# Rings for the weight preparation of an 8-core attention and feed-forward kernel: five half blocks converted in place, three for the scales, two for the probabilities

**Trace summary.** How to read it: one execution, slowest core, us unless ns; L and a number is a source line. 1 busy time by engine, 2 the same in 40 slices (tenths; PEclk the granted TensorE clock), 3 DMA queues, 4 the chain that set the end, 5 groups by cost and what they waited for, 6 DMA issues and landing times.

```text
span 1650.3 us, 29035 instructions; the slowest of 8 cores (1641.8 to 1650.3 us)
## 1 busy us (share of the span) xinstructions
PE 1573.0 (95%) x8816; PEld 764.6 (46%) x8816; DVE 1007.5 (61%) x1833; ACT 778.1 (47%) x1333; POOL 605.2 (37%) x692
## 2 busy tenths in 40 slices
PE   5999999999999999999989999999999999899997
PEld 2454455555554444444444444544444444444444
DVE  3775633546766756867786465764475653954658
ACT  4572404534443442435365454554454554544545
POOL 0000000004786876877525334144332353143340
PEclk9999999999999999999999999999999999999999
DMA  7693200215676785756557000600006000330004
GB/s 238 199 268 87 93 1 5 74 52 146 204 214 196 193 238 155 202 162 186 162 175 253 1 27 26 205 1 1 26 27 204 1 26 1 114 117 1 26 26 154
DMA packets 65477, 185.15 MB, mean 112 GB/s; under 512 B 14512, under 2 KB 14896, under 8 KB 65328
## 3 DMA queue, kind: packets, MB, share of 16 engines
q1 hardware_dynamic: 36144, 108.66, 20.1%
q0 software_dynamic: 24576, 57.87, 12.9%
q10 hardware_dynamic: 4608, 16.78, 3.2%
HBM read 136.17 MB, written 48.23 MB: 112 GB/s over the span
## 4 chain that ended last, share of the span: by engine, by line
PE 68%; DVE 13%; issue 7%; DMA 6%; ACT 3%; POOL 2%; DVEq 1%; SPq 0%; ACTq 0%; POOLq 0%
PE PQf L794 11%; PE AV L712 9%; PE AV L640 6%; PE PQf L815 6%; PE PQf L675 6%; PE AV L794 6%; PE AV L675 5%; DMA sct<-scT 3%; PE AV L815 3%; PE AV L770 2%; PE PQf L665 2%; PE AV L665 2%; DVE xr L1082 2%; PE PQf L593 2%; DVE bn L874 2%
## 5 line engine op out<-in xcount | busy, mean ns | idle before, releaser
L712 PE MATMUL AV<-RK,ptr 128*128 128x512 bf16 x1056 | 254.3, 383 | 2.1 <-ACT xr L1283 2.1
L554 POOL TENSOR_TENSOR gTA<-yA 128x512 bf16<-128x512 f32 x96 | 102.1, 1067 | 328.6 <-ACT yA L1241 328.5
L1275 ACT COPY ptr<-PT 128x512 bf16<-128x512 bf16 (+3 forms) x144 | 78.9, 548 | 274.9 <-PE PT L701 274.5
L483 POOL DMA_DIRECT2D qwt<-qwT x96 | 58.6, 610 | 391.4 <-PE AV L712 391.4
L554 POOL TENSOR_TENSOR gTB<-xr 128x512 bf16<-128x512 f32 x96 | 122.0, 1281 | 96.1 <-DVE xr L1073 91.2
L529 POOL TENSOR_TENSOR tw<-tw,sct 128x512 f32<-128x512 f32 x96 | 128.2, 1335 | 58.7 <-DMA sct<-scT 51.7
L712 PEld LDWEIGHTS AV<-RK,ptr 128*128 128x128 bf16 x1056 | 98.0, 99 | 96.2 <-issue 6.1
L1073 DVE TENSOR_SCALAR xr<-PQf,b1c 128x512 f32<-128x512 f32 x64 | 47.5, 743 | 132.0 <-PE PQf L794 131.9
L675 PE MATMUL PQf<-RK,qT 128*128 128x512 bf16 (+2 forms) x528 | 122.7, 375 | 0.9 <-DVE qT L970 0.9
L794 PE MATMUL PQf<-hTbB,RK 128*128 128x512 bf16 x512 | 120.9, 379 | 0.0
L794 PE MATMUL PQf<-hTbA,RK 128*128 128x512 bf16 x512 | 119.6, 379 | 0.0
(11 more groups left out here) (198 smaller groups left out, 2985.6 us busy)
## 6 DMA issues: line engine op xcount, KB each, us to landing
qwt<-qwT POOLq DMA_DIRECT2D x96, 256.0 KB, 4.7
sct<-scT POOLq DMA_DIRECT2D x96, 256.0 KB, 5.6
xr<-x ACTq DMA_DIRECT2D x32, 512.0 KB, 5.2
xr<-x SPq DMA_DIRECT2D x32, 512.0 KB, 5.5
x2s<-xr SPq DMA_DIRECT2D x32, 512.0 KB, 4.6
h0s<-x2nT SPq DMA_DIRECT2D x32, 256.0 KB, 5.2
xtD<-x2s SPq DMA_DIRECT2D x16, 512.0 KB, 4.9
out<-hTfA SPq DMA_DIRECT2D x16, 512.0 KB, 5.1
```

The source lines that it names most:

```text
L554: g.tensor_tensor(out=sl(gT[e], m, 512), in0=ya, in1=ya, op=ALU.mult).then_inc(g_sq, 1)
L712: mm = t.matmul(AV1[:, h * 512:(h + 1) * 512], lhsT=ptr[:, (k % 2) * 512 + b * 128:(k % 2) * 512 + (b + 1) * 128], rhs=val(c, b, h), start ...
L1275: a.copy(out=ptr[:, (k % 2) * 512:(k % 2) * 512 + w * 128], in_=PT[y % 2][:, 0:w * 128]).then_inc(a_pt, 1)
```

**Old kernel.**

| | before |
|---|---|
| time, median of 3 | 1649.29 us (1649.13 to 1651.81) |
| profiled execution, its own time | 1651.86 us |
| span of its slowest core (core 5) | 1650.3 us |
| spans of the eight cores | 1641.8 to 1650.3 us |
| mean granted TensorE clock | 0.993 to 0.998 |
| PE busy | 1573.0 us (95%) |
| DVE busy | 1007.5 us (61%) |
| ACT busy | 778.1 us (47%) |
| POOL busy | 605.2 us (37%) |
| GpSimd converts one unit, mean of 96 | 688 ns |
| GpSimd multiplies one unit by its scales, mean of 96 | 1335 ns |
| chain that ended last | PE 68%, DVE 13%, issue 7%, DMA 6%, ACT 3%, POOL 2% |
| of it, waits for the landing of scales | 3% |

**Computes.**

```python
x = x + layernorm(attention(layernorm(x), Wq, Wk, Wv, Wo))      # causal, one head of 1024
x = x + layernorm(ffn(layernorm(x), qweights, scales, biases, lora_a, lora_b))

def dequant(q, scale):                      # q: int32 values 0..15, 6 x 1024 x 1024
    return (q / 7.5 - 1.0) * repeat(scale, 16, axis=1)

def linear(x, q, scale, bias, la, lb):      # one of six layers
    return x @ dequant(q, scale).T + bias + (x @ la.T) @ lb.T

def ffn(h):
    for blk in range(3):
        y = gelu(layernorm(linear(h, 2 * blk)))
        h = linear(y, 2 * blk + 1) + h
    return h
```

**Patch.** The integers and the converted values of a unit now share one place: the conversion writes over its own input. There are five such places (before: two for the integers and three for the converted values) and three for the scales (before: two). To make room the probabilities have two places of 512 values and not four. GpSimd's order of work changes with it: after the multiply of unit u it issues the scales of unit u + 3, then waits until VectorE is done with unit u - 3, then issues the integers of unit u + 2. The store of block k - 2 stands at the end of the first unit of block k; before, the store of block k - 1 stood inside the second unit of block k.

```diff
-        d_qw = [sem("d_qw%d" % i) for i in range(2)]
-        d_sc = [sem("d_sc%d" % i) for i in range(2)]
+        d_qw = [sem("d_qw%d" % i) for i in range(5)]
+        d_sc = [sem("d_sc%d" % i) for i in range(3)]
...
-            [("qwt", 1024, I32), ("tw0", 512, F32), ("tw1", 512, F32), ("sct", 1024, F32), ("wst0", 1024, BF16), ("wst1", 1024, BF16)],
+            [("qwt", 2048, I32)],
+            [("twt", 2048, F32), ("sct", 1024, F32), ("wst0", 1024, BF16), ("wst1", 1024, BF16)],
...
-            [("qT", 4096, BF16), ("pr", 2048, BF16), ("ptr", 1024, BF16), ("x2n", 1024, BF16)])
+            [("qT", 4096, BF16), ("pr", 1024, BF16), ("sct2", 512, F32), ("ptr", 1024, BF16), ("x2n", 1024, BF16)])
...
-        TW = (tw0, tw1, tw2)
+        QW = [qwt[:, i * 512:(i + 1) * 512] for i in range(4)] + [qwt4[:]]
+        TW = [twt[:, i * 512:(i + 1) * 512] for i in range(4)] + [twt4[:]]
+        SC = [sct[:, 0:512], sct[:, 512:1024], sct2[:]]
...
@@ GpSimd @@
-                for h in range(2):
-                    load_q(0, h)
-                    load_s(0, h)
+                NU = 2 * NL * NJ
+                for u in range(2):
+                    load_q(u)
+                    load_s(u)
                 load_lab(0)
                 load_lab(1)
+                load_q(2)
+                load_s(2)
+                load_q(3)
+                load_q(4)
                 for k in range(NL * NJ):
                     for h in range(2):
                         u = 2 * k + h
-                        th = TW[u % 3][:]
-                        if u >= 3:
+                        g.wait_ge(d_qw[u % 5], 16 * (u // 5 + 1))
+                        g.tensor_scalar(out=TW[u % 5], in0=QW[u % 5], scalar1=1.0 / 7.5, scalar2=-1.0, op0=ALU.mult,
+                                        op1=ALU.add).then_inc(g_tw, 1)
+                        g.wait_ge(d_sc[u % 3], 16 * (u // 3 + 1))
+                        g.wait_ge(g_tw, 2 * u + 1)
+                        g.tensor_tensor(out=TW[u % 5], in0=TW[u % 5], in1=SC[u % 3], op=ALU.mult).then_inc(g_tw, 1)
+                        if u + 3 < NU:
+                            g.wait_ge(g_tw, 2 * u + 2)
+                            load_s(u + 3)
+                        if 5 <= u + 2 < NU:
                             k3, h3 = divmod(u - 3, 2)
                             if not centred(k3):
                                 g.wait_ge(v_pq, pq_lw[k3, h3] + 1)
                             elif h3:
                                 g.wait_ge(v_ws, k3 + 1)
                             else:
                                 g.wait_ge(v_cen, ncen[k3] + 1)
-                        g.wait_ge(d_qw[h], 16 * (k + 1))
-                        g.tensor_scalar(out=th, in0=sl(qwt, h, 512), scalar1=1.0 / 7.5, scalar2=-1.0, op0=ALU.mult,
-                                        op1=ALU.add).then_inc(g_tw, 1)
-                        if k and h and k <= STORED:
-                            store_w(k - 1)
-                        g.wait_ge(d_sc[h], 16 * (k + 1))
-                        g.wait_ge(g_tw, 2 * u + 1)
-                        g.tensor_tensor(out=th, in0=th, in1=sl(sct, h, 512), op=ALU.mult).then_inc(g_tw, 1)
-                        if k + 1 < NL * NJ:
-                            load_q(k + 1, h)
-                            g.wait_ge(g_tw, 2 * u + 2)
-                            load_s(k + 1, h)
+                            load_q(u + 2)
+                        if k >= 2 and h == 0 and k - 2 < STORED:
+                            store_w(k - 2)
...
@@ TensorE, turn_p @@
-                        mm = t.transpose(sl(bank, b, 128), pr[:, (k % 4) * 512 + b * 128:(k % 4) * 512 + (b + 1) * 128],
+                        mm = t.transpose(sl(bank, b, 128), pr[:, (k % 2) * 512 + b * 128:(k % 2) * 512 + (b + 1) * 128],
...
@@ ScalarE @@
-                        if k >= 4:
-                            a.wait_ge(p_pt, pt_p[k - 4] + 1)
-                        a.activation(out=pr[:, (k % 4) * 512:(k % 4) * 512 + w * 128],
+                        if k >= 2:
+                            a.wait_ge(p_pt, pt_p[k - 2] + 1)
+                        a.activation(out=pr[:, (k % 2) * 512:(k % 2) * 512 + w * 128],
```

More of the change, by code:

```diff
@@ L268, in build @@
         RK = [RK0] + [EO(nc.sbuf_tensor("RK%d" % c, [128, 8192], BF16)) for c in range(1, NG - 1)]
-        hTbA, hTbB, qwt, tw0, tw1, sct, wst0, wst1, RK7 = views(
+        hTbA, hTbB, qwt, twt, sct, wst0, wst1, RK7 = views(
             [("hTbA", 4096, BF16), ("hTbB", 4096, BF16)],
-            [("qwt", 1024, I32), ("tw0", 512, F32), ("tw1", 512, F32), ("sct", 1024, F32), ("wst0", 1024, BF16), ("wst1", 1024, BF16)],
+            [("qwt", 2048, I32)],
+            [("twt", 2048, F32), ("sct", 1024, F32), ("wst0", 1024, BF16), ("wst1", 1024, BF16)],
             [("RK7", 8192, BF16)])
@@ L281, in build @@
             [("SR", 9 * 512, F32)])
-        wst, b1row, gTA, gTB, qT, pr, ptr, x2n = views(
+        wst, b1row, gTA, gTB, qT, pr, sct2, ptr, x2n = views(
             [("wst", 4096, F32)], [("b1row", 3072, F32)], [("gTA", 4096, BF16), ("gTB", 4096, BF16)],
-            [("qT", 4096, BF16), ("pr", 2048, BF16), ("ptr", 1024, BF16), ("x2n", 1024, BF16)])
+            [("qT", 4096, BF16), ("pr", 1024, BF16), ("sct2", 512, F32), ("ptr", 1024, BF16), ("x2n", 1024, BF16)])
         loB, xtB, xr = views([("loB", 4096, BF16), ("xtB", 2048, F32)], [("xr", 4096, F32)])
@@ L288, in build @@
                                    [("x2nT", 2048, BF16)])
-        lab, tw2, qS, maskn, rsum, mx, xtD = views(
-            [("lab", 1536, BF16), ("tw2", 512, F32), ("qS", 1024, BF16), ("maskn", 128, BF16),
+        labq, qwt4, lab, twt4, qS, maskn, rsum, mx, xtD = views(
+            [("labq", 1536, BF16), ("qwt4", 512, I32)],
+            [("lab", 1536, BF16), ("twt4", 512, F32), ("qS", 1024, BF16), ("maskn", 128, BF16),
              ("rsum", 8 * NJ, F32), ("mx", 2 * NJ, F32)],
@@ L480, in _, with load_q, load_s @@
             def _(g):
-                def load_q(k, h):
+                def load_q(u):
+                    k, h = divmod(u, 2)
                     l, j = layer(k), k % NJ
-                    g.dma_start(out=sl(qwt, h, 512), in_=qwT_h[l, j * 128:(j + 1) * 128, h * 512:(h + 1) * 512]
-                                ).then_inc(d_qw[h], 16)
-                def load_s(k, h):
+                    g.dma_start(out=QW[u % 5], in_=qwT_h[l, j * 128:(j + 1) * 128, h * 512:(h + 1) * 512]
+                                ).then_inc(d_qw[u % 5], 16)
+                def load_s(u):
+                    k, h = divmod(u, 2)
                     l, j = layer(k), k % NJ
-                    g.dma_start(out=sl(sct, h, 512), in_=scT_h[l, j * 8:(j + 1) * 8, h * 512:(h + 1) * 512]
-                                .unsqueeze(1).broadcast_to([8, 16, 512])).then_inc(d_sc[h], 16)
+                    g.dma_start(out=SC[u % 3], in_=scT_h[l, j * 8:(j + 1) * 8, h * 512:(h + 1) * 512]
+                                .unsqueeze(1).broadcast_to([8, 16, 512])).then_inc(d_sc[u % 3], 16)
                 def store_w(k):
@@ L1029, in _ @@
                             u = pq_lw[k, h]
-                            th = TW[(2 * k + h) % 3][:]
+                            th = TW[(2 * k + h) % 5]
                             v.wait_ge(g_tw, 4 * k + 2 * h + 2)
@@ L1051, in _ @@
                             for h in range(2):
-                                v.tensor_scalar(out=weight_home(k, h), in0=TW[(2 * k + h) % 3][:],
+                                v.tensor_scalar(out=weight_home(k, h), in0=TW[(2 * k + h) % 5],
                                                 scalar1=nmw[:, k % 2:k % 2 + 1], scalar2=None,
```

**After the run.** Change in run time: +1.8%.

| | before | after |
|---|---|---|
| time, median of 4 | 1650.55 us (1649.13 to 1652.37) | 1683.22 us (1680.30 to 1689.56) |
| ratio to before, 95% interval | 1 | 1.0184 [1.0157, 1.0211] |
| profiled execution, its own time | 1651.86 us | 1685.23 us |
| span of its slowest core | 1650.3 us | 1683.7 us |
| TensorE busy | 1573.0 us | 1576.9 us |

What follows compares the result with a forecast made beforehand. TensorE was taken to bound the kernel; about 5 us from avoided waits plus perhaps 1 us of clock, less about 2 us of new waits for integers, left 4 us: 1645 us, range 1637 to 1653 us.

Steps and rivals of the forecast that it cites:

- Where the change acts: Only between 400 and 850 us, where TensorE idles 8.6 and 6.0 us and the lower clock costs some 3.5 us.
- The scales: GpSimd's loads: a third place puts their 5.6 us landing behind two units of work; most of 51.7 us waits go.
- The top rate therefore hardly changes: GpSimd catching up: two units took 7.5 us before and take 7.9 us after, more if the landing stretches.
- The lead: GpSimd ahead of VectorE: converted values can be one unit further ahead; the lead is what is won.
- the sum: VectorE's 31.4 us of waits: half avoided, a third of that reaching TensorE, about 5 us; net gain 4 us.
- the half that was to be avoided: Half of VectorE's 31.4 us of waits for GpSimd, a third of it reaching TensorE, about 5 us.
- The rival: Integers queued behind scales land in 6 us or more, VectorE waits near 800 us: 1653 us; slower by over 0.2%: 0.16.
- The probabilities: Two places cost nothing: before each exponential ScalarE already waited for that transpose, for the copy of the step before.

**Why the prediction was wrong.**

**The main cause.** The change lengthened a loop on GpSimd. It issues the integers of unit u + 2 behind the multiply of unit u, behind a stand until that multiply has finished (0.57 us, 44.9 us in all), and behind the issue of the scales (0.66 us). A unit is half a block of weights; the stand is the time for which GpSimd waits for its own multiply. The integers are issued just two units ahead, and the loop from one issue to the next for the same half holds their landing, conversion, multiply, stand and the issue of scales. So GpSimd falls behind where the landing is long: with a landing of 8.1 us a block took 11.5 us, and TensorE asks for one every 7.4 to 7.8 us in its even stretches. With nothing else changed, issuing the integers ahead of the scales took the time from 1683 to 1648 us, a ratio to the kernel before of 0.9929 [0.9900, 0.9957] in place of 1.0184. Each half of that cure gave part of it: integers first but with the stand 1.0021 [1.0010, 1.0032], scales first without the stand 1.0075 [1.0046, 1.0104]. That the order and the stand are the cause is shown by these runs; that they act through the length of the loop is read from the traces.

**Where the change acts.** Said: only between 400 and 850 us. Right in that it acts in the preparation alone, which now ends later, at some 870 us. TensorE's last low-rank product, one of a pair in each block, begins 34.8 us later, the span is 33.4 us longer. TensorE's idle time from 400 to 850 us rose from 16.6 to 36.3 us; the granted clock of 0.97 over 400 us costs 12 us by estimate, where before 0.99 over 200 us and 0.93 over 50 us cost 5.5 us; and from 850 to 900 us, where the preparation now still runs, the idle time is 8.5 us and not 4.2 us.

**The scales.** Said: the third place takes away most of the 51.7 us of waits for them. Right, none is left that counts.

**The step that failed: "The top rate therefore hardly changes".** The forecast set landing 5.6 + 1.9 = 7.5 us for two units before against landing 4.7 + 3.2 = 7.9 us after, and took a difference of 0.4 us per block for nothing. What stands behind the landing was about right in size: by the timelines 1.84 us before (from the start of a multiply that waited for scales to the next issue of scales, 462.08 - 460.24) and 3.26 us after, although the stand of 0.57 us was not seen and a second issue was counted in its stead. The landing was mis-sized: 5.1 us in the median and up to 8.7 us, not 4.7 us. With the 0.1 us from a landing to the start of its use the loop is 5.1 + 0.1 + 3.3 = 8.5 us at a median landing and 11.5 us at one of 8.1 us, where the old one had 7.5 and 10 us. So a block of two units takes 1.0 us longer than before, and not 0.4 us. In the densest stretch, 440 to 515 us, the landing that the loop waits for is 6.0 us in the median in both, of scales before and of integers now, and the loops are 7.9 and 9.4 us; with the integers issued first they land in 5.3 us there, and their loop is 5.3 + 0.1 + 2.0 = 7.4 us. Of these 2.0 us of difference 1.3 us are the stand and the place of the issue, and 0.7 us the landing.

That did not follow even from the forecast's own 7.9 us. TensorE's even stretches ask for a block every 7.4 to 7.8 us, so the old loop was just fast enough at a median landing, and the new one is not. The debt is not steady, though: behind every eight to twelve blocks some 20 us pass without one, and from 660.1 us, where the integers land in 4.9 us in the median, eight blocks take the changed kernel 62.1 us, and the same eight took 61.2 us before. The loss comes in single steps where landings are long: behind the stretch with 6.0 us the twelfth block begins at 513.4 us and not 500.4 us. A rate that is at its limit can't be traded for a lead of one unit.

**The lead.** Said: one more unit of lead is what is won. It is there only when GpSimd gets ahead. In the changed kernel it hardly did: VectorE waited 20.3 + 5.8 + 4.5 + 3.8 = 34.4 us for GpSimd, where before it waited 19.0 + 12.4 + 3.3 = 34.7 us, of which the sum took up 31.4 us, and it waited 46.8 us for stores besides. Of the half that was to be avoided, nothing was. With the integers first the lead does appear: VectorE waits 1.5 us for GpSimd, GpSimd waits 24.8 us for VectorE at one line, and the kernel gains 0.7%. So the gain that the forecast expected from the lead is there in a loop that can keep up.

**The rival.** The way to the other side was named: integers queued behind scales, landing in 6 us or more. Its mechanism is most of what happened: the landing was 5.1 us in the median over all, but 6.0 us from 440 to 515 us, and GpSimd's catching-up got slower; it left out that the way behind the landing grew by more. Its price was 4 us over the kernel before and 33 us were measured. It was priced as one late block near 800 us, while the loop fell short from the seventh block on, which begins at 463.3 us and not 459.6 us.

**The store.** It was not spoken of. Issued later, it showed 39.7 us of waits in front of VectorE at one line, but with the store put back alone the kernel stayed at 1.0173 [1.0143, 1.0204], and those waits became 40.6 us of waits for GpSimd. It was the last of two waits to end, not the one that mattered. In the kernel before, with the late store alone, two executions took 1657.85 and 1665.44 us beside 1652.69 to 1661.72 us; whatever it costs there is not settled more closely.

**The probabilities.** Said: two places cost nothing. The kernel with two places and the integers first is 0.7% faster than the one with four, so they don't explain the loss; they were not tried alone, and a small cost of their own is not excluded.

**What early means for a load.** Issuing the integers 0.6 to 1.3 us later, once per unit, cost 1 to 2.5% of the whole. The Trainium skill, "DMA: Bandwidth & Descriptors", Rules for kernel authors, says to issue a DMA early and wait on it late; the traces agree, and here early has to be counted in the issuing engine's own loop. Loads of 256 KB took 4.7 to 6.0 us in the median in these kernels, and 8.1 us in a busy stretch. The same page's fit for one DMA from GpSimd (Anatomy of one DMA) gives 2.0 us plus bytes over 436 GB/s, an estimate of 2.6 us for 256 KB; the measurement decides. The issue of the integers begins 1.21 us after the start of a multiply of 1.27 us, the issue that waits for its semaphore 1.84 us after. "GPSIMD Engine Reference" of the Trainium skill, Instruction dispatch, says that an instruction counts as complete when its data has landed in SBUF while the next may start sooner; the traces agree.

**What to carry to other kernels.**

When one engine issues loads and computes on them, write out the loop from the issue of a load to the issue that its use allows, with every semaphore wait in it, and put first the load with the least distance to its use: a deeper ring for one operand helps nothing if its issue pushes the other operand's back. An issue that needs the just finished instruction belongs behind one that doesn't, so that its wait is hidden. And a wait named in a profile is the last to end; before it is called the cause, ask what would have ended next.

**What the runs showed of the hardware.**

- GpSimd begins the issue of a DMA that waits for nothing 1.21 us after the start of a multiply of 1.27 us; one that waits for the multiply's semaphore begins 1.84 us after, a stand of 0.57 us, 78 times in the changed kernel.
- Of two loads of 256 KB issued 0.6 us apart, the scales landed in 5.6 to 6.0 us in the median when issued second and in 4.8 to 5.3 us when issued first. The integers followed the order less: 4.7 to 5.1 us issued first, 5.1 to 5.2 us issued second. From 440 to 515 us their medians on the eight cores were 5.3 to 6.0 us in the changed kernel and 4.4 to 5.7 us in the one with the two issues exchanged. Single landings of integers in the changed kernel reached 8.7 us, with the DMA engines busy 0.66 of the time from 400 to 600 us.
- A wait that a profile names can be replaced by another of the same size: 39.7 us of VectorE's waits for a store became 40.6 us of waits for GpSimd's multiply at the same instruction when the store was issued earlier, with the ratio to the kernel before 1.0184 and then 1.0173.
